# Routing weights applied by VectorE to each expert's output as it is added to the tokens, in a new order of instructions

**Profile.** How to read it: one execution, slowest core, us unless ns; L and a number is a source line. 1 busy time by engine, 2 the same in 40 slices (tenths; PEclk the granted TensorE clock), 3 DMA queues, 4 the chain that set the end, 5 groups by cost and what they waited for, 6 DMA issues and landing times.

```text
span 76.9 us, 2554 instructions; the slowest of 8 cores (76.2 to 76.9 us)
## 1 busy us (share of the span) xinstructions
PE 68.3 (89%) x964; PEld 55.3 (72%) x964; DVE 59.8 (78%) x191; ACT 52.0 (68%) x138; POOL 43.2 (56%) x96
## 2 busy tenths in 40 slices
PE   3999999998978798979899776998999999999960
PEld 3779594737556694546794426888999999999950
DVE  3809699999999758799978899886394596698940
ACT  3311138899999998685868647899979568748200
POOL 7500304997984187895718979105674798434300
PEclk9999999999999999999999999999999999999999
DMA  1858619500000000160000000000000000000011
GB/s 7 233 179 227 184 49 334 191 18 0 9 4 0 0 13 0 32 243 2 13 0 0 9 0 0 0 9 0 0 0 4 9 0 0 0 0 0 9 68 68
DMA packets 2204, 3.67 MB, mean 48 GB/s; under 512 B 512, under 2 KB 1680, under 8 KB 2064
## 3 DMA queue, kind: packets, MB, share of 16 engines
q1 hardware_dynamic: 2048, 3.31, 14.0%
q10 hardware_dynamic: 144, 0.20, 0.7%
HBM read 3.25 MB, written 0.26 MB: 46 GB/s over the span
## 4 chain that ended last, share of the span: by engine, by line
PE 54%; DVE 17%; ACT 16%; issue 5%; POOL 5%; ACTq 0%; POOLq 0%
PE score_bank L478 5%; PE o_bank L898 5%; PE d_bank L898 5%; DVE neg_max L509 4%; PE score_bank L501 4%; PE score_bank L535 4%; DVE shifted L526 3%; ACT probs_t L543 3%; PE score_bank L801 2%; ACT k_second L375 2%; PE score_bank L837 2%; PE score_bank L839 2%; PE c_bank L837 2%; PE score_bank L838 2%; PE c_bank L839 2%
## 5 line engine op out<-in xcount | busy, mean ns | idle before, releaser
L871 POOL TENSOR_SCALAR up_one<-up_one 128x256 f32<-128x256 f32 x16 | 6.6, 415 | 9.0 <-ACT up_one L859 4.5
L509 DVE TENSOR_REDUCE neg_max<-score_bank 128x8 f32<-128x512 f32 x16 | 10.3, 681 | 0.5 <-PE score_bank L501 0.5
L535 PE MATMUL score_bank<-near_sb,shifted 128*128 128x128 f32 x64 | 9.3, 276 | 0.4 <-DVE shifted L526 0.4
L543 ACT ACTIVATE probs_t<-score_bank 128x512 f32<-128x512 f32 x16 | 9.0, 600 | 0.9 <-PE score_bank L535 0.8
L535 PEld LDWEIGHTS score_bank<-near_sb,shifted 128*128 128x128 f32 x64 | 7.2, 141 | 3.1 <-DVE shifted L526 3.1
L878 DVE SCALAR_TENSOR_TENSOR silu<-silu,score_bank 128x256 f32<-128x256 f32 x16 | 6.0, 414 | 0.9 <-PE score_bank L801 0.9
L561 PEld LDWEIGHTS o_bank<-v_bd,probs_t 128*32 128x32 f32 x512 | 5.1, 110 | 2.1 <-ACT probs_t L543 1.4
L888 DVE TENSOR_TENSOR act_e<-silu,up_one 128x256 f32<-128x256 f32 x16 | 6.5, 445 | 0.0
L375 ACT ACTIVATE k_second<-d_bank,masked_bk,keys_sb 128x512 f32<-128x512 f32 x8 | 5.9, 782 | 0.1
L561 PE MATMUL o_bank<-v_bd,probs_t 128*32 128x18 f32 x512 | 5.9, 187 | 0.0
L314 POOL TENSOR_TENSOR gu_lo<-w_gate_up,gu_hi 128x256 fp32r<-128x256 f32 x8 | 5.7, 727 | 0.0
(11 more groups left out here) (217 smaller groups left out, 210.7 us busy)
## 6 DMA issues: line engine op xcount, KB each, us to landing
w_gate_up<-in_gate_up SPq DMA_DIRECT2D x1, 1024.0 KB, 11.8
w_down<-in_down SPq DMA_DIRECT2D x1, 512.0 KB, 4.4
w_sq<-in_squares SPq DMA_DIRECT2D x1, 448.0 KB, 7.1
far_sb<-in_far SPq DMA_DIRECT2D x1, 256.0 KB, 6.4
out<-x_sb SPq DMA_DIRECT2D x2, 128.0 KB, 1.7
early_sb<-in_early ACTq DMA_DIRECT2D x1, 192.0 KB, 3.5
near_sb<-in_near SPq DMA_DIRECT2D x1, 192.0 KB, 3.4
x_sb<-in_x_in SPq DMA_DIRECT2D x1, 192.0 KB, 6.2
```

The lines of the kernel that those rows point to most:

```text
L509: dve.tensor_reduce(neg_max[:, i, s * HALF:(s + 1) * HALF], by_score(score_banks[i % 2][s][:]), AX.X, ALU.max, negate=True).then_inc(max_d ...
L535: mm = pe.transpose(score_banks[i % 2][s][:, n * P:(n + 1) * P], shifted[i % 2][:, s, n * P:(n + 1) * P], ident[:])
L543: act.activation(probs_t[i % 2][:, s * PAIRS:(s + 1) * PAIRS, :], score_banks[i % 2][s][:].rearrange("p (n t) -> p n t", t=P), ACT.Exp, sc ...
L871: pool.tensor_scalar(up_one[k][:], up_one[k][:], LIMIT + 1.0, 1.0 - LIMIT, ALU.min, ALU.max).then_inc(clipped, 1)
```

**Starting point.**

| what | value |
|---|---|
| median of 3 runs | 78.34 us (78.33 to 78.69) |
| the profiled execution's own time | 78.79 us |
| its span, slowest core | 76.9 us (cores: 76.2 to 76.9) |
| granted TensorE clock | 1.0 on every core |
| busy: TensorE matmul, weight load | 68.3 us (89%), 55.3 us (72%) |
| busy: VectorE, ScalarE, GpSimd | 59.8 us (78%), 52.0 us (68%), 43.2 us (56%) |
| chain that ended last, by engine | TensorE 54%, VectorE 17%, ScalarE 16%, issue 5%, GpSimd 5% |

**Computes.**

```python
logits = flat @ router_weight.T + router_bias
scores = jax.nn.softmax(logits, axis=-1)
topk_vals, topk_idx = jax.lax.top_k(scores, K)                   # K = 2
w = jnp.zeros((T, E), scores.dtype).at[jnp.arange(T)[:, None], topk_idx].set(topk_vals)
gu = jnp.einsum('th,ehf->tef', flat, gate_up_proj) + gate_up_bias
gate = jnp.minimum(gu[..., :I], LIMIT)
up = jnp.clip(gu[..., I:], -LIMIT, LIMIT)
act = (up + 1.0) * gate * jax.nn.sigmoid(gate * ALPHA)
down = jnp.einsum('tei,eih->teh', act, down_proj) + down_bias
out = jnp.einsum('teh,te->th', down, w)
...
x = x + _L1_ffn_ref(_layernorm(x, axis=-1), ...)
```

**Modification.** The spreading matmuls and VectorE's multiplication of silu by spread weights are gone. Each unit's down product is written to a PSUM place of its own (two units to a bank, four banks in turn, and one place in a gate and up bank for unit 14), not accumulated. VectorE reads it, multiplies it by the routing weight of each token (one value per partition) and adds it to x, tile by tile: two instructions of 128 columns for each unit. The limit on silu moves into the multiplication by the up part. The biases are one plain float32 matmul over 8 partitions for each tile, added to x by VectorE in one step for each half. The split of weights and biases in two parts, the zeroed rows and the selecting matrix are gone too. The instruction lists of all four engines are rewritten in a new order, in the attention stages as well; below only the part of the mixture is shown.

```diff
-        bias_alpha = sb("bias_alpha", [P, D])
-        bias_hi = sb("bias_hi", [P, D], F32R)
-        bias_lo = sb("bias_lo", [P, D], F32R)
-        select = sb("select", [P, EXPERTS], F32R)
+        bias_alpha = sb("bias_alpha", [EXPERTS, D])
...
-        w_split = [sb(f"w_split{g}", [P, HALF_TILES, 2, EXPERTS]) for g in range(HALVES)]
-        w_tok_t = [sb(f"w_tok_t{g}", [P, HT], F32R) for g in range(HALVES)]
+        w_rows = [sb(f"w_rows{g}", [EXPERTS, HT]) for g in range(HALVES)]
...
 
         def set_down_bias(dve):
-            dve.wait_ge(route_loaded, 64)
-            dve.scalar_tensor_tensor(bias_alpha[:], w_down_bias[:], ALPHA, zeros[:, 0:D], ALU.mult, ALU.add).then_inc(down_bias_ready, 1)
-            dve.wait_ge(down_bias_ready, 1)
-            dve.tensor_tensor(bias_hi[:], bias_alpha[:], zeros[:, 0:D], ALU.add).then_inc(down_bias_ready, 1)
-            dve.wait_ge(down_bias_ready, 2)
-            dve.tensor_tensor(bias_lo[:], bias_alpha[:], bias_hi[:], ALU.subtract).then_inc(down_bias_ready, 1)
-
-        def set_select(dve):
-            dve.wait_ge(keys_loaded, 16)
-            dve.wait_ge(zeros_set, 1)
...
-        SPREAD_BANKS = score_banks[1]
-        SUM_BANKS = [o_bank, d_bank]
+        OUT_BANKS = [score_banks[1][0], score_banks[1][1], o_bank, d_bank]
+        out_of = lambda u: (GU_BANKS[u % 2], 0) if u == UNITS - 2 else (OUT_BANKS[u // 2 % 4], u % 2)
         COL_LOGITS = HT
-        LINKS = 11
+        LINKS = 10
+        BIAS_AT = EXPERTS // 2
+        SUM_STEPS = HALF_TILES * EXPERTS + 1
+        sum_step = lambda e, j: HALF_TILES * e + j + (e >= BIAS_AT)
 
         def measure_moe(dve, t):
             dve.wait_ge(attended[1], t + 1)
@@ -713,7 +698,7 @@
...
-            dve.wait_ge(chain[g], 10)
-            dve.tensor_tensor(w_split[g][:, :, 0, :].bitcast(F32R), w_tok[g][:], zeros[:, 0:HALF_TILES * EXPERTS].rearrange("p (j e) -> p j e", e=EXPERTS), ALU.add).then_inc(chain[g], 1)
-            dve.wait_ge(chain[g], 11)
-            dve.tensor_tensor(w_split[g][:, :, 1, :], w_tok[g][:], w_split[g][:, :, 0, :], ALU.subtract).then_inc(chain[g], 1)
 
         def turn_weights(pe, g):
 
-            pe.wait_ge(chain[g], LINKS + 1)
+            pe.wait_ge(chain[g], LINKS)
             for j in range(HALF_TILES):
-                mm = pe.transpose(MOE_BANKS[g][0:2 * EXPERTS, j * P:(j + 1) * P], w_split[g][:, j].rearrange("p s e -> p (s e)"), ident[:])
+                mm = pe.transpose(MOE_BANKS[g][0:EXPERTS, j * P:(j + 1) * P], w_tok[g][:, j, :], ident[:])
             mm.then_inc(w_turned, 1)
 
         def copy_weights(act, g):
             act.wait_ge(w_turned, g + 1)
-            if g == 0:
-                act.wait_ge(rows_zeroed, 1 + HALVES)
-            act.copy(w_tok_t[g][0:2 * EXPERTS, :], MOE_BANKS[g][0:2 * EXPERTS, 0:HT]).then_inc(w_copied, 1)
-
-        def spread_weights(pe, n):
-
-            g, first = divmod(2 * n, EXPERTS)
-            pe.wait_ge(w_copied, g + 1)
-            if n == 0:
-                pe.wait_ge(select_ready, 1)
-                pe.wait_ge(probs_ready, 2 * RUNS)
-            if n >= 2:
-                pe.wait_ge(weighed, 2 * (n - 1))
-            for k in (0, 1):
-                mm = pe.matmul(SPREAD_BANKS[n % 2][:, k * HT:(k + 1) * HT],
-                               select[:, first + k:first + k + 1].to_broadcast([P, P]), w_tok_t[g][:], start=True, stop=True)
-            mm.then_inc(w_spread, 1)
-
-        def start_sums(pe, g):
-
+            act.copy(w_rows[g][:], MOE_BANKS[g][0:EXPERTS, 0:HT]).then_inc(w_copied, 1)
+
+        def sum_biases(pe, g):
             pe.wait_ge(w_copied, g + 1)
             if g == 0:
-                pe.wait_ge(attn_ready, RUNS)
-                pe.wait_ge(down_bias_ready, 3)
-            else:
-                pe.wait_ge(attended[1], TILES)
+                pe.wait_ge(down_bias_ready, 1)
             for j in range(HALF_TILES):
                 tokens = slice(j * P, (j + 1) * P)
-                pe.matmul(SUM_BANKS[g][:, tokens], w_tok_t[g][:, tokens], bias_hi[:], start=(j == 0), stop=False)
-                pe.matmul(SUM_BANKS[g][:, tokens], w_tok_t[g][:, tokens], bias_lo[:], start=False, stop=False)
+                mm = pe.matmul(MOE_BANKS[g][:, tokens], w_rows[g][:, tokens], bias_alpha[:], start=True, stop=True)
+            mm.then_inc(biases_summed, 1)
...
-        def weigh_unit(dve, u):
-
-            k, n = u % SLOTS, u // 2
-            dve.wait_ge(silu_done, u + 1)
-            dve.wait_ge(w_spread, n + 1)
-            dve.scalar_tensor_tensor(silu[:, k], silu[:, k], SILU_LIMIT, SPREAD_BANKS[n % 2][:, (u % 2) * HT:(u % 2 + 1) * HT],
-                                     ALU.min, ALU.mult).then_inc(weighed, 1)
-
         def act_unit(dve, u):
             k = u % SLOTS
-            dve.wait_ge(weighed, u + 1)
+            dve.wait_ge(silu_done, u + 1)
             dve.wait_ge(clipped, u + 1)
             if u >= SLOTS:
 
                 dve.wait_ge(down_done, u - SLOTS + 1)
-            dve.tensor_tensor(act_e[k][:], silu[:, k], up_one[k][:], ALU.mult).then_inc(act_ready, 1)
+            dve.scalar_tensor_tensor(act_e[k][:], silu[:, k], SILU_LIMIT, up_one[k][:], ALU.min, ALU.mult).then_inc(act_ready, 1)
 
         def down_unit(pe, u):
-            g, e = divmod(u, EXPERTS)
-            k, last = u % SLOTS, e == EXPERTS - 1
+            e, k = u % EXPERTS, u % SLOTS
+            bank, place = out_of(u)
             pe.wait_ge(act_ready, u + 1)
             if u == 0:
                 pe.wait_ge(down_loaded, 16)
+                pe.wait_ge(probs_ready, 2 * RUNS)
+            elif u == 4:
+                pe.wait_ge(attn_ready, RUNS)
+            elif u == 6:
+                pe.wait_ge(attended[1], TILES)
+            elif u == UNITS - 2:
+                pe.wait_ge(up_copied, UNITS - 1)
+            elif u == UNITS - 1:
+                pe.wait_ge(summed[0], SUM_STEPS)
+            elif u >= 2 * len(OUT_BANKS) and u % 2 == 0:
+
+                pe.wait_ge(summed[0], sum_step(u - 2 * len(OUT_BANKS) + 1, 1) + 1)
             for j in range(HALF_TILES):
-                tokens = slice(j * P, (j + 1) * P)
-                mm = pe.matmul(SUM_BANKS[g][:, tokens], act_e[k][:, tokens], w_down[:, e, :], start=False, stop=last and j == HALF_TILES - 1)
+                at = place * HT + j * D
+                mm = pe.matmul(bank[:, at:at + D], act_e[k][:, j * P:(j + 1) * P], w_down[:, e, :], start=True, stop=True)
             mm.then_inc(down_done, 1)
 
-        def finish_half(dve, g):
-            dve.wait_ge(down_done, EXPERTS * (g + 1))
+        def add_output(dve, u):
+            g, e = divmod(u, EXPERTS)
+            bank, place = out_of(u)
+            dve.wait_ge(down_done, u + 1 if u >= UNITS - 2 else u // 2 * 2 + 2)
+            if e == 0:
+                dve.wait_ge(chain[g], LINKS)
+            for j in range(HALF_TILES):
+                t, at = g * HALF_TILES + j, place * HT + j * D
+                if e:
+                    dve.wait_ge(summed[g], HALF_TILES * BIAS_AT + 1 if e == BIAS_AT else sum_step(e - 1, j) + 1)
+                dve.scalar_tensor_tensor(x_all[:, t, :], bank[:, at:at + D], w_tok[g][:, j, e:e + 1], x_all[:, t, :], ALU.mult, ALU.add).then_inc(summed[g], 1)
+
+        def add_biases(dve, g):
+            dve.wait_ge(biases_summed, g + 1)
+            dve.wait_ge(summed[g], HALF_TILES * BIAS_AT)
             xs = x_all[:, g * HALF_TILES:(g + 1) * HALF_TILES, :]
-            dve.tensor_tensor(xs, SUM_BANKS[g][:, 0:HT].rearrange("p (j d) -> p j d", d=D), xs, ALU.add).then_inc(finished, 1)
+            dve.tensor_tensor(xs, MOE_BANKS[g][:, 0:HT].rearrange("p (j d) -> p j d", d=D), xs, ALU.add).then_inc(summed[g], 1)
 
...
-                sp.wait_ge(rows_zeroed, 1)
-                sp.dma_start(w_down_bias[0:EXPERTS, :], down_bias).then_inc(route_loaded, 16)
-                sp.dma_start(w_down_bias[EXPERTS:2 * EXPERTS, :], down_bias).then_inc(route_loaded, 16)
+                sp.dma_start(w_down_bias[:], down_bias).then_inc(route_loaded, 16)
                 sp.dma_start(w_down[:], down).then_inc(down_loaded, 16)
                 for g in range(HALVES):
-                    sp.wait_ge(finished, g + 1)
+                    sp.wait_ge(summed[g], SUM_STEPS)
                     tiles = slice(g * HALF_TILES, (g + 1) * HALF_TILES)
...
@@ order of TensorE, from the middle of the mixture of experts @@
-                start_sums(pe, 0)
                 project_out(pe, 3)
-                spread_weights(pe, 0)
-                spread_weights(pe, 1)
+                down_unit(pe, 0)
                 gate_up_unit(pe, 4)
+                down_unit(pe, 1)
                 gate_up_unit(pe, 5)
+                down_unit(pe, 2)
+                gate_up_unit(pe, 6)
                 turn_moe(pe, 2)
-                spread_weights(pe, 2)
-                down_unit(pe, 0)
-                gate_up_unit(pe, 6)
-                spread_weights(pe, 3)
+                down_unit(pe, 3)
+                gate_up_unit(pe, 7)
```

(236 more changed lines are left out.)

92 lines of the change are left out of this document (40 added, 52 removed).

**After the run.** New time over old: 1.0025, so close to no change.

| | before | after |
|---|---|---|
| median, all runs of the comparison | 78.64 us (20 runs) | 78.86 us (20 runs) |
| ratio after to before | | 1.0025, 95% interval 1.0014 to 1.0037 |
| span of the slowest core, profiled execution | 76.9 us | 77.1 us |
| TensorE matmul, VectorE busy | 68.3, 59.8 us | 66.2, 60.4 us |

What follows compares the result with a forecast made beforehand. The prediction took TensorE to bound the kernel from about 54 us: 1.9 us of spreading leaves it, the tail gives part back, VectorE ends at 73.8 instead of 74.7 us, a 0.9 us gain; forecast 77.5 us, range 76.3 to 78.9 us.

Steps and rivals of the forecast that it cites:

- The tail: From the last gate and up product's end, about 69.2 us, to VectorE's last addition at 73.8 us: 4.6 us.
- The first step: From about 54 us to the end TensorE bounds the kernel, so removing eight spreading steps counts in full: 1.9 us.
- The second step: From 54 us on VectorE's load grows from 15.3 to about 16.9 us, which TensorE can still outrun.
- The new order of the first 54 us: The reordered chain across VectorE, ScalarE and TensorE before 54 us: counted as zero, able to move either way.
- The way to the other side: VectorE falls behind, TensorE waits about 1 us for activations, attention stages lose 0.7 us: 79.1 us; slower by over 0.5%: 0.19.

**Why the prediction was wrong.**

The change took the spreading of the routing weights off TensorE and gave VectorE 32 additions of 128 columns, in a new order. The prediction was 77.5 us, 0.9 us faster than before; measured was 78.86 us against 78.64 us, a loss of 0.2 us (ratio 1.0025, interval 1.0014 to 1.0037). The time lies just inside the predicted range of 76.3 to 78.9 us, but the forecast gain did not come.

**The main cause of the measured outcome:** from 66 us to the end VectorE, not TensorE, sets the time. On the slowest core it is busy for 3.00 of 3 us in both stretches from 66 to 72 us (2.45 and 2.63 us before), and the tail, from the end of the last gate and up product to VectorE's last addition, grew from 4.03 to 5.37 us (medians of eight cores). That took back the 0.88 us that TensorE gained between its first and its last gate and up product. With all additions cut to 8 of 128 columns the kernel took 77.29 us, 1.5 us less than the changed kernel and 1.65% less than the one before, and the tail was 4.03 us again.

**The first step, that TensorE bounds the kernel and so all that leaves it counts in full, was wrong.** In the kernel before, TensorE was busy without a gap from 54 to 74 us and carried the whole chain, but other engines were close behind. Leaving 1.4 us of spreading matmuls out of the kernel before, with nothing added anywhere, made it only 0.5 us faster, and TensorE then waited for ScalarE. In the changed kernel the last gate and up product should have come 1.46 us sooner after the first (1.9 us of spreading and one bias sum of 0.45 us gone, two down units of 0.89 us moved ahead of it); it came 0.88 us sooner. Two places explain the rest (medians of eight cores). The first half's bias sum is one: from the end of the matmul ahead of it to the end of the matmul behind it 0.95 us pass, where 0.56 us passed before. The new order at 52 us is the other: from the end of unit 1's products to the end of the first matmul of unit 2 it takes 2.01 us, where it took 1.81 us with one transposition of 0.11 us more in it. There TensorE waits for ScalarE, whose activation table load of 1.28 us now begins 1.03 us after the first gate and up product and not 0.12 us after it. That makes 0.4 and 0.3 us, against the 0.6 us missing, or 0.7 us with the transposition.

**The second step, that TensorE can still outrun VectorE, was wrong, and the sign hung on it.** The load from 54 us on was given as 16.9 us; it is 17.6 us in the median of the cores, 18.0 us on the slowest. The additions make this difference: they take 8.4 us, not 7.7 us, because one starts 0.26 us after the other and not 0.24 us. But even the load as it was given does not show that VectorE keeps up: what counts is what stands in its list near the end. The 0.24 us was scaled from instructions whose factor is a constant. With a constant in place of the routing weight the additions start 0.20 us apart, so reading a factor per partition costs 0.06 us each time, and that alone is worth 1.2 us of the kernel's time (77.65 us without it). The trace of the kernel before hinted at the price, in the attention layers: a scalar_tensor_tensor of 512 columns with a factor per partition took 733 ns, a tensor_tensor of the same width, which has no factor, 680 ns.

**The tail was added up as 4.6 us and is 5.4 us.** The sum supposed that VectorE stands idle when the last gate and up product ends, and begins 0.9 us later with the outputs of units 10 and 11. It is behind instead: it is still adding units 8 and 9, the activations of units 13 and 14 follow, and units 10 and 11 begin 1.3 us after that product. That is 0.4 us. The two units with the wait behind them take 1.2 us, not 1.0 us, and the last four units 2.15 us, not 1.9 us; biases and activation take 0.1 us less than set. Together 0.8 us, the whole error of this term.

**The new order of the first 54 us was counted as zero.** Up to the first gate and up product that holds within what profiles differ by: it starts at 49.18 us before and at 48.60 us in another kernel with the same early order, and at 48.86 to 49.05 us in the six kernels with the new one. Behind it the new order costs the 0.3 us at 52 us named above.

**The way to the other side that the prediction named had the right engine.** It let VectorE fall behind, but it priced that with 1 us of waits on TensorE and a loss of 0.7 us in the attention stages, and gave 79.1 us. TensorE's one wait near the end is 0.30 us; the time was lost behind TensorE's work, in VectorE's own list.

**Rivals.** GpSimd's 2.9 us power, which the second half's weights wait for, is not the main cause: with a multiplication of 0.2 us in its place the kernel took 78.61 us, 0.25 us less than the changed one, and VectorE still ended last. Where the additions stand decides their price: cheaper by 0.06 us each in the first half only they gave 0.36 us, in the second half only 0.98 us.

**What to carry to other kernels.**

An engine that is busy without a gap need not be the only limit: before counting its relief in full, look how far behind it the others are, in the same stretch. When work moves from the engine with the most matmuls to the one that finishes the output, add up that engine's own list from the last input on, with everything that is still queued ahead, not from the moment at which data arrive. Price an instruction by a row with the same kind of operands, as a factor per partition is not free, and keep small accumulating steps away from the last microseconds: 16 additions made cheaper by 0.06 us each there gave back 0.98 us, all of it.

**What the runs showed of the hardware.**

- A VectorE scalar_tensor_tensor over 128 float32 columns, one input from PSUM, starts 0.20 us after the one before with a constant factor and 0.26 us after it with a factor read per partition (0.28 and 0.34 us long each). The Trainium skill, page "Vector Engine (DVE) Microarchitecture Reference", section "Measured stream behaviour on trn2", gives 1.0417 ns per column and about 75 ns per instruction; by my estimate from these figures that is 0.21 us for 128 columns. The runs with the constant agree. With the factor per partition the measured 0.26 us decides, and so does the measured 0.16 us for 8 columns with such a factor, where the same estimate gives 0.08 us.
- GpSimd's power over 128x16 float32 took 2.91 us, a multiplication in its place 0.22 us.
- The two bias matmuls of 128 columns over 8 partitions in float32 (four records) took 0.64 us in the chain, four records of down products over 128 partitions 0.44 to 0.45 us. Inside the group the records end 0.11 us apart; the first ends 0.30 us after the matmul of 128 partitions ahead of it, and the next matmul of 128 partitions 0.31 us after the last of them, where 0.12 us is usual between such matmuls. No run here shows why.
- ScalarE's activation table load took 1.28 us in every kernel.
